# Products of zeros in TensorE's gaps, and new orders of all instruction streams

### Which function is being tuned?

```python
def step(state, inp):                       # selective scan, 16 states, 256 channels
    d, b, c, u = inp
    dA = jnp.exp(d[..., None] * A)
    state = state * dA + (d * u)[..., None] * b[:, None, :]
    return state, jnp.einsum('bdn,bn->bd', state, c)
...
y = (jnp.moveaxis(ys, 0, 2) + D[None, :, None] * x) * silu(z)
...
x = x + _L0_xattn_ref(ctx_1024, _layernorm(x), ...)      # conv, x_dbl, dt, the scan, the gate
x = x + _L0_ffn_ref(_layernorm(x), ...)                  # ternary gate/up 256->1024, Hadamard, down
x = x + _L1_xattn_ref(_layernorm(x), ctx_1024, ...)      # softmax(q k) of the context, times x
x = x + _L1_ffn_ref(_layernorm(x), w_fc, w_proj)         # ternary 256->1024, gelu, 1024->256
```

### Which lines change?

A tile of zeros NIL (128 x 256) is set by VectorE, and TensorE gets a new piece, `fill`, which multiplies NIL by NIL and adds the product to Y. The strings of all five engines are new; PE_ORDER holds 37 fills: 8, 13, 12 and 4 in the scans of batches 0 to 3. Two parts of PE_ORDER are shown below, and the first lines of SP_ORDER; the sets of pieces are the same apart from the fills.

```diff
+        NIL = sb("NIL", [P, L])
...
+        s_nil = sem("s_nil")
...
+            def fill(b):
+
+                pe.wait_ge(s_nil, 1)
+                pe.matmul(Y[:, 0, :], NIL[:, 0:P], NIL[:, :], start=False, stop=False, skip_group_check=True)
...
+            dve.memset(NIL[:, :], 0.0).then_inc(s_nil, 1)
...
 PE_ORDER = """
-sm_qk 0, sm_qk 1, sm_energy 0, sm_energy 1, conv 0, sm_turn 0, xdbl 0, sm_qk 2, sm_turn 1, dt_rows 0,
-sm_energy 2, conv 1, xdbl 1, sm_qk 3, skip 0, sm_turn 2, sm_energy 3, ysum 0 0, ysum 0 1, ysum 0 2,
-weight_sums 0, weight_sums 1, dt_rows 1, ysum 0 3, ysum 0 4, weight_means 0, sm_turn 3, ysum 0 5,
+sm_qk 0, sm_qk 1, sm_energy 0, sm_energy 1, conv 0, sm_turn 0, sm_turn 1, sm_qk 2, xdbl 0, dt_rows 0, skip 0,
+fill 0, sm_energy 2, conv 1, xdbl 1, sm_turn 2, weight_sums 0, ysum 0 0, fill 0, fill 0, fill 0, sm_qk 3,
+dt_rows 1, weight_sums 1, ysum 0 1, ysum 0 2, sm_energy 3, ysum 0 3, ysum 0 4, fill 0, fill 0, weight_means 0,
+fill 0, fill 0, ysum 0 5, sm_turn 3, weight_means 2, ysum 0 6, ysum 0 7, turn_y 0, weight_means 1, conv 2,
...
-gate_up 0 2, xdbl 2, gate_up 0 3, turn_x 0 0, turn_x 0 1, hadamard 0 0, hadamard 0 1, turn_x 0 2, dt_rows 2,
-turn_x 0 3, hadamard 0 2, hadamard 0 3, skip 1, ysum 1 0, ysum 1 1, turn_q2 0 0, turn_q2 0 1, down 0 0,
-down 0 1, turn_x2 0, attend 0, ysum 1 2, ysum 1 3, turn_x3 0, fc 0 0, fc 0 1, ysum 1 4, ysum 1 5, fc 0 2,
+turn_q1 0, gate_up 0 0, gate_up 0 1, gate_up 0 2, xdbl 2, gate_up 0 3, turn_x 0 0, turn_x 0 1, hadamard 0 0,
+hadamard 0 1, skip 1, fill 1, turn_x 0 2, dt_rows 2, fill 1, turn_x 0 3, fill 1, hadamard 0 2, ysum 1 0,
+ysum 1 1, hadamard 0 3, ysum 1 2, fill 1, fill 1, fill 1, turn_q2 0 0, turn_q2 0 1, down 0 0, down 0 1, fill 1,
...
 SP_ORDER = """
-load_ctx 0, load_qk, load_ctx 1, load_conv, load_ctx 2, load_x 1, load_weight 1, load_small, load_eye,
-load_x 0, load_weight 2, store_bc 0, load_weight 0, load_b 0 0, load_c 0 0, load_b 0 1, load_ctx 3,
+load_ctx 0, load_qk, load_ctx 2, load_ctx 1, load_x 1, load_x 0, load_conv, load_small, load_eye, load_x 3,
+load_weight 2, load_weight 3, load_weight 1, store_bc 0, load_weight 0, load_b 0 0, load_b 0 1, load_c 0 0,
...
```

More of the change, by code:

```diff
@@ L49 @@
 PE_ORDER = """
-sm_qk 0, sm_qk 1, sm_energy 0, sm_energy 1, conv 0, sm_turn 0, xdbl 0, sm_qk 2, sm_turn 1, dt_rows 0,
-sm_energy 2, conv 1, xdbl 1, sm_qk 3, skip 0, sm_turn 2, sm_energy 3, ysum 0 0, ysum 0 1, ysum 0 2,
-weight_sums 0, weight_sums 1, dt_rows 1, ysum 0 3, ysum 0 4, weight_means 0, sm_turn 3, ysum 0 5,
-weight_means 2, ysum 0 6, ysum 0 7, turn_y 0, weight_means 1, conv 2, turn_q1 0, gate_up 0 0, gate_up 0 1,
-gate_up 0 2, xdbl 2, gate_up 0 3, turn_x 0 0, turn_x 0 1, hadamard 0 0, hadamard 0 1, turn_x 0 2, dt_rows 2,
@@ L55 @@
-turn_x 0 3, hadamard 0 2, hadamard 0 3, skip 1, ysum 1 0, ysum 1 1, turn_q2 0 0, turn_q2 0 1, down 0 0,
-down 0 1, turn_x2 0, attend 0, ysum 1 2, ysum 1 3, turn_x3 0, fc 0 0, fc 0 1, ysum 1 4, ysum 1 5, fc 0 2,
-ysum 1 6, ysum 1 7, fc 0 3, turn_h 0 0, turn_y 1, turn_h 0 1, turn_h 0 2, turn_h 0 3, project 0 0, project 0 1,
-turn_q1 1, gate_up 1 0, gate_up 1 1, skip 2, gate_up 1 2, gate_up 1 3, conv 3, turn_x 1 0, turn_x 1 1, xdbl 3,
-hadamard 1 0, hadamard 1 1, ysum 2 0, ysum 2 1, dt_rows 3, turn_x 1 2, turn_x 1 3, hadamard 1 2, hadamard 1 3,
@@ L60 @@
[L60 to L69, removed]
@@ L70 @@
-turn_h 4 0, turn_h 4 1, project 3 0, project 4 0
+sm_qk 0, sm_qk 1, sm_energy 0, sm_energy 1, conv 0, sm_turn 0, sm_turn 1, sm_qk 2, xdbl 0, dt_rows 0, skip 0,
[3 more added lines that the diff above has]
+turn_q1 0, gate_up 0 0, gate_up 0 1, gate_up 0 2, xdbl 2, gate_up 0 3, turn_x 0 0, turn_x 0 1, hadamard 0 0,
@@ new lines @@
+hadamard 0 1, skip 1, fill 1, turn_x 0 2, dt_rows 2, fill 1, turn_x 0 3, fill 1, hadamard 0 2, ysum 1 0,
+ysum 1 1, hadamard 0 3, ysum 1 2, fill 1, fill 1, fill 1, turn_q2 0 0, turn_q2 0 1, down 0 0, down 0 1, fill 1,
+turn_x2 0, attend 0, ysum 1 3, turn_x3 0, fc 0 0, ysum 1 4, fill 1, fill 1, fc 0 1, ysum 1 5, fill 1, fc 0 2,
+fill 1, fill 1, fill 1, ysum 1 6, ysum 1 7, fc 0 3, skip 2, turn_h 0 0, turn_y 1, turn_h 0 1, fill 2,
+turn_h 0 2, turn_h 0 3, project 0 0, fill 2, project 0 1, turn_q1 1, gate_up 1 0, ysum 2 0, gate_up 1 1,
@@ new lines @@
+gate_up 1 2, conv 3, gate_up 1 3, xdbl 3, turn_x 1 0, turn_x 1 1, fill 2, hadamard 1 0, hadamard 1 1,
+dt_rows 3, ysum 2 1, turn_x 1 2, turn_x 1 3, hadamard 1 2, hadamard 1 3, fill 2, fill 2, fill 2, fill 2,
+fill 2, ysum 2 2, ysum 2 3, turn_q2 1 0, turn_q2 1 1, down 1 0, down 1 1, ysum 2 4, ysum 2 5, fill 2,
+turn_x2 1, attend 1, turn_x3 1, fill 2, fill 2, fill 2, fc 1 0, ysum 2 6, ysum 2 7, fc 1 1, turn_y 2, fc 1 2,
+fc 1 3, skip 3, turn_h 1 0, fill 3, fill 3, ysum 3 0, turn_q1 2, gate_up 2 0, ysum 3 1, turn_h 1 1, turn_h 1 2,
@@ new lines @@
+gate_up 2 1, gate_up 2 2, turn_h 1 3, gate_up 2 3, project 1 0, turn_x 2 0, turn_x 2 1, hadamard 2 0,
+hadamard 2 1, ysum 3 2, ysum 3 3, turn_x 2 2, turn_x 2 3, hadamard 2 2, hadamard 2 3, project 1 1, turn_q2 2 0,
+turn_q2 2 1, down 2 0, down 2 1, fill 3, turn_x2 2, ysum 3 4, attend 2, ysum 3 5, turn_x3 2, fc 2 0, fill 3,
+ysum 3 6, ysum 3 7, fc 2 1, turn_y 3, turn_y 4, fc 2 2, fc 2 3, turn_q1 3, turn_h 2 0, gate_up 3 0, turn_h 2 1,
+turn_q1 4, gate_up 3 1, gate_up 4 0, turn_h 2 2, turn_h 2 3, gate_up 4 1, project 2 0, turn_x 3 0, turn_x 3 1,
@@ L71 @@
+hadamard 3 0, turn_x 4 0, turn_x 4 1, hadamard 3 1, hadamard 4 0, hadamard 4 1, project 2 1, turn_q2 3 0,
+turn_q2 4 0, down 3 0, down 4 0, turn_x2 3, attend 3, turn_x2 4, turn_x3 3, attend 4, fc 3 0, turn_x3 4,
+fc 3 1, fc 4 0, fc 4 1, turn_h 3 0, turn_h 3 1, turn_h 4 0, turn_h 4 1, project 3 0, project 4 0
 """
 ACT_ORDER = """
-sm_bias 0, sm_bias 1, sm_exp 0, sm_exp 1, silu_u 0, sm_copy 0, exp_a, copy_xd 0, sm_bias 2, exp_dt 0,
-sm_copy 1, sm_exp 2, ln_dt 0, silu_u 1, decay 0 0, decay 0 1, weight_abs 0, decay 0 2, sm_bias 3, weight_abs 1,
@@ L75 @@
[L75 to L89, removed]
@@ L90 @@
-quant_y 3 0, quant_y 3 1, quant_y 4 0, quant_y 4 1, copy_q2 3 0, copy_q2 4 0, copy_x2 3, copy_x2 4, copy_x3 3,
-copy_x3 4, gelu 3 0, gelu 3 1, gelu 4 0, gelu 4 1, copy_h 3 0, copy_h 3 1, copy_h 4 0, copy_h 4 1
+sm_bias 0, sm_bias 1, sm_exp 0, sm_exp 1, sm_copy 0, silu_u 0, exp_a, copy_xd 0, sm_bias 2, exp_dt 0,
+sm_copy 1, sm_exp 2, ln_dt 0, silu_u 1, decay 0 0, decay 0 1, weight_abs 0, copy_xd 1, sm_copy 2, decay 0 2,
+weight_abs 1, weight_abs 2, decay 0 3, decay 0 4, weight_abs 3, weight_abs 4, decay 0 5, decay 0 6, sm_bias 3,
@@ new lines @@
+weight_sign 3, decay 0 7, sm_exp 3, exp_dt 1, weight_sign 4, sm_copy 3, ln_dt 1, silu_z 0, silu_z 1,
+weight_sign 1, decay 1 0, decay 1 1, weight_sign 0, silu_u 2, gate_silu 0 0, gate_silu 0 1, gate_silu 0 2,
+gate_silu 0 3, copy_x 0 0, copy_x 0 1, decay 1 2, copy_xd 2, decay 1 3, quant_y 0 0, quant_y 0 1,
+weight_sign 2, copy_x 0 2, copy_x 0 3, exp_dt 2, decay 1 4, decay 1 5, quant_y 0 2, quant_y 0 3, copy_q2 0 0,
+copy_q2 0 1, ln_dt 2, copy_x2 0, decay 1 6, copy_x3 0, decay 1 7, gelu 0 0, gelu 0 1, decay 2 0, decay 2 1,
@@ new lines @@
+gelu 0 2, gelu 0 3, copy_h 0 0, copy_h 0 1, copy_h 0 2, copy_h 0 3, decay 2 2, decay 2 3, silu_z 2,
+gate_silu 1 0, gate_silu 1 1, gate_silu 1 2, silu_z 3, silu_u 3, gate_silu 1 3, copy_x 1 0, copy_x 1 1,
+copy_xd 3, decay 2 4, decay 2 5, quant_y 1 0, quant_y 1 1, copy_x 1 2, copy_x 1 3, exp_dt 3, decay 2 6,
+quant_y 1 2, quant_y 1 3, decay 2 7, copy_q2 1 0, copy_q2 1 1, ln_dt 3, copy_x2 1, decay 3 0, copy_x3 1,
+decay 3 1, gelu 1 0, gelu 1 1, gelu 1 2, gelu 1 3, decay 3 2, copy_h 1 0, decay 3 3, gate_silu 2 0, copy_h 1 1,
@@ new lines @@
+copy_h 1 2, gate_silu 2 1, gate_silu 2 2, copy_h 1 3, gate_silu 2 3, decay 3 4, copy_x 2 0, copy_x 2 1,
+decay 3 5, decay 3 6, quant_y 2 0, quant_y 2 1, copy_x 2 2, copy_x 2 3, quant_y 2 2, quant_y 2 3, copy_q2 2 0,
+copy_q2 2 1, decay 3 7, copy_x2 2, copy_x3 2, gelu 2 0, gelu 2 1, gelu 2 2, gelu 2 3, copy_h 2 0,
+gate_silu 3 0, copy_h 2 1, gate_silu 3 1, gate_silu 4 0, copy_h 2 2, copy_h 2 3, gate_silu 4 1, copy_x 3 0,
+copy_x 3 1, copy_x 4 0, copy_x 4 1, quant_y 3 0, quant_y 3 1, quant_y 4 0, quant_y 4 1, copy_q2 3 0,
@@ L92 @@
+copy_q2 4 0, copy_x2 3, copy_x2 4, copy_x3 3, copy_x3 4, gelu 3 0, gelu 3 1, gelu 4 0, gelu 4 1, copy_h 3 0,
+copy_h 3 1, copy_h 4 0, copy_h 4 1
 """
 DVE_ORDER = """
[L94 to L102, removed]
@@ L103 @@
-scan 2 1, hidden_mean 0 0, hidden_stats 0 2, rows_x1 1, hidden_stats 0 3, read_out 2 0, read_out 2 1,
-range4 0 0, hidden_mean 0 1, rows_out 0 0, quant1 1, fix_q1 1, range4 0 1, times_up 1 0, times_up 1 1,
-times_up 1 2, rows_out 0 1, times_up 1 3, scan 2 2, read_out 2 2, scan 2 3, read_out 2 3, scales2 1 0,
-scan 2 4, scan 2 5, read_out 2 4, scales2 1 1, read_out 2 5, quant2 1 0, quant2 1 1, lost 3, scan 2 6,
-scan 2 7, rows_x2 1, softplus 3, read_out 2 6, dt_u 3, rows_x3 1, read_out 2 7, scan 3 0, read_out 3 0,
@@ L108 @@
[L108 to L117, removed]
@@ L118 @@
```

(57 more changed lines are left out.)

11 lines of the change are left out of this document (6 added, 5 removed).

### What does the profiler show before the change?

How to read it: one execution, slowest core, us unless ns; L and a number is a source line. 1 busy time by engine, 2 the same in 40 slices (tenths; PEclk the granted TensorE clock), 3 DMA queues, 4 the chain that set the end, 5 groups by cost and what they waited for, 6 DMA issues and landing times.

```text
span 317.9 us, 3861 instructions
## 1 busy us (share of the span) xinstructions
PE 245.2 (77%) x1048; PEld 166.8 (52%) x1052; DVE 256.0 (81%) x473; ACT 203.3 (64%) x376; POOL 194.2 (61%) x157
## 2 busy tenths in 40 slices
...
GB/s 137 339 165 362 284 170 57 231 66 1 66 3 70 132 66 132 37 163 0 0 1 144 24 186 14 136 133 0 69 0 1 33 2 0 0 3 16 0 3 49
DMA packets 9734, 26.21 MB, mean 82 GB/s; under 512 B 2024, under 2 KB 4208, under 8 KB 9072
## 3 DMA queue, kind: packets, MB, share of 16 engines
...
...
## 4 chain that ended last, share of the span: by engine, by line
PE 35%; DVE 23%; issue 15%; POOL 14%; ACT 7%; DMA 4%; SPq 1%; DVEq 0%; POOLq 0%; ACTq 0%
PE R L700 6%; PE R L607 6%; DVE HP L1000 6%; POOL G L1287 5%; POOL PR L1297 4%; PE Y L480 3%; DVE Z L1010 3%; DMA BS<-bc 3%; PE R L674 3%; PE R L444 2%; PE R L583 2%; DVE XM L1088 2%; PE R L688 2%; ACT SG L818 1%; PE R L597 1%
## 5 line engine op out<-in xcount | busy, mean ns | idle before, releaser
L1287 POOL TENSOR_TENSOR G<-BS,DTU 128x1024 f32<-128x1024 f32 x32 | 75.2, 2369 | 8.9 <-DVE DTU L933 8.9
L1000 DVE TENSOR_TENSOR_SCAN HP<-HP,G 128x1024 f32<-128x1024 f32 x32 | 72.8, 2287 | 3.4 <-ACT HP L772 3.4
L772 ACT ACTIVATE HP<-DT,ANEG 128x255 f32<-128x255 f32 x128 | 53.1, 464 | 0.1
L1297 POOL TENSOR_TENSOR PR<-Z 128x512 f32<-128x512 f32 x32 | 40.8, 1285 | 5.9 <-PE Y L480 3.8
L480 PE MATMUL Y<-PR,EYE 128*128 128x256 f32 x128 | 38.8, 446 | 7.0 <-POOL PR L1297 7.0
L1010 DVE TENSOR_TENSOR Z<-CS,HP 128x1024 f32<-128x1024 f32 x32 | 38.6, 1214 | 0.9 <-POOL PR L1297 0.4
L480 PEld LDWEIGHTS Y<-PR,EYE 128*128 128x128 f32 x128 | 27.5, 224 | 16.7 <-POOL PR L1297 11.7
L674 PE MATMUL R<-WFC,X3T 128*128 128x512 f32 x52 | 27.8, 661 | 10.3 <-ACT HG L866 7.4
L1266 POOL TENSOR_TENSOR RS<-VE,MHALF 128x2 f32<-128x2 f32 (+1 forms) x15 | 10.1, 674 | 40.4 <-DVE VE L1034 36.2
L700 PE MATMUL R<-WPR,HT 128*128 128x256 f32 x112 | 27.4, 401 | 1.3 <-ACT HT L876 0.7
L607 PE MATMUL R<-HAD,XTS 128*128 128x256 f32 x112 | 27.3, 399 | 0.5 <-ACT XTS L825 0.5
...
## 6 DMA issues: line engine op xcount, KB each, us to landing
...
X<-in_x SPq DMA_DIRECT2D x4, 256.0 KB, 5.9
...
```

Source lines behind the costliest of these rows:

```text
L772: i = act.activation(HP[:, g % 2, n, 1:L], DT[:, b % 2, c, 1:L], ACT.Exp, scale=ANEG[:, c, NQ * q + n:NQ * q + n + 1])
L1000: dve.tensor_tensor_scan(hh, hh, G[:, g % NG, :, :].rearrange("p n l -> p (n l)"), 0.0, ALU.mult, ALU.add).then_inc(s_scan, 1)
L1287: pool.tensor_tensor(G[:, g % NG, :, :], BS[:, n % NBC, :, :], DTU[:, b % 2, c, :].unsqueeze(1).to_broadcast([P, NQ, L]), ALU.mult).then_i ...
L1297: pool.tensor_tensor(PR[:, g % 2, :, :], Z[:, g % NZ, 0:2, :], Z[:, g % NZ, 2:4, :], ALU.add).then_inc(s_pair, 1)
```

### How long did it take before?

| | |
|---|---|
| time, median of 3 runs | 318.97 us (318.61 to 319.63) |
| the profiled execution: its own time, its span | 319.74 us, 317.9 us |
| mean granted TensorE clock | 0.934 |
| TensorE busy | 245.2 us, 77% |
| VectorE busy | 256.0 us, 81% |
| ScalarE busy | 203.3 us, 64% |
| GpSimd busy | 194.2 us, 61% |
| DMA | 26.21 MB, mean 82 GB/s |

### What happened to the run time?

Change in run time: +1.6%.

The changed kernel takes 323.31 us, the median of 4 runs (321.90 to 324.56), against 318.79 us for the kernel before beside it (317.16 to 319.63). The ratio is 1.0157, with a 95% interval of 1.0121 to 1.0193: slower by 1.6%.

A forecast was written before the change was run, and what follows sets the result against it. Where fills act, TensorE was not taken as the bound: ScalarE, then GpSimd and VectorE, were full or nearly so. 318.97 - 2.0 (clock) + 1.5 (fills on the chain) - 1.5 (orders) = 317.0 us, range 311.5 to 322.0.

The forecast's parts named there:

- The clock gives back 2.0 us: On the chain's TensorE pieces at low clock: about two places like a Hadamard pair (1.1 us) give back 2.0 us.
- A fill costs 0.40 us, 14.8 us in all: On TensorE: 37 added products at 399 ns each, 14.8 us, set against some 73 us of TensorE idle.
- Four fills delay the chain by 1.5 us: In closed TensorE gaps: a fill pushes the next piece back 0.4 us; four such fills add 1.5 us.
- The new orders bring 1.5 us, and the start nothing: Between the scans, better orders close waits for an estimated 1.5 us; the start's loads were called a risk, not a gain.
- The extra weight loads at the start are a risk: At the start: three weight loads, not two, precede the first B and C store; the 5.17 us broadcast behind is on-chain.
- After 256 us nothing changes: In the last stretch of some 62 us: the clock is already 1.00 and no fill is added.
- The opposite case that the prediction named: Whole kernel: ten on-chain fills (4.0 us), first scan 1.5 us later, clock 2.0 us back: 322.5 us; slower overall 0.30.

### Why was the prediction wrong?

It forecast 317.0 us, faster, and the kernel became slower by 1.57% (323.31 us, outside the range up to 322.0).

**The main cause: the new order of the first 31 us makes the first scan 4.0 us late, and nothing behind it takes the delay up.** With the start alone put back in the changed kernel it took 319.74 us, ratio 1.0029 (0.9988 to 1.0070) instead of 1.0157: 1.28 of the 1.57 percentage points, about 4.1 us. In the profiled executions of these two kernels the one with the new start is 4.0 us late at the first scan, 4.2 at the ninth, and 5.8 from the fifteenth to the end; the medians of all runs lie 3.6 us apart. With the new start alone put into the kernel before, that took 321.81 us, ratio 1.0123 (1.0028 to 1.0217). The largest part is one swap on ScalarE, the copy of the softmax ahead of the silu of U, the convolved input from which dt is made: with silu first again the changed kernel took 320.87 us, ratio 1.0070 (1.0036 to 1.0105).

The 4.0 us of the profiled execution are made up so. U is written 2.4 us later (18.27 us against 15.90), 1.6 us of it by the swap, behind which a table load waits. The clock was 0.57 between 22 and 26 us, where the new start has pieces that the first dt waits for: 1.6 us. The first fill stood among these: 0.5 us. And at full clock without that fill the way from U to the first scan is 0.5 us shorter in the new order (14.7 us against 15.2).

The parts of the whole, as steps of the ratio: the new orders behind the start cost 0.55 points, the fills on top of them give back 0.26 (not told from zero), the new start costs 1.28; together 1.57.

Point by point:

- *The clock gives back 2.0 us.* Right in kind, not in size as far as the runs go. With all fills taken out of the changed kernel it took 328.36 us instead of 323.31, and its granted clock fell from 0.936-0.951 to 0.905-0.924 (1.0262 against 1.0157 as ratios, whose intervals meet). With the old start, putting the fills in moved the median from 321.37 to 319.74 us. The mean clock of the profiled execution was 0.936 all the same, near the 0.934 of before; with the start put back the kernel with its fills had 0.957, and 0.945 to 0.957 over its ten runs. Why the late start goes with a lower clock was not isolated. Worked out from the means, the time at half clock is 2 x (1 - 0.936) x 322.8 = 41 us in the changed kernel and 2 x (1 - 0.957) x 317.0 = 27 us with the old start. On this the page "TensorE: Matmul & The Clock Gate" of the Trainium skill, section "HAM oscillation — how this bites in real kernels", tells of a kernel in which TensorE waits for data between bursts of products and each next burst starts at the low clock. The fall at 22 us agrees with that only in part: TensorE had waited, with 3.95 us busy of 6, but for 0.96 us at the longest. Two kernels with the same 3.95 us kept 1.00 there, and one with the old start and no fills, with 4.82 us busy of 6, fell to 0.57 as well. So these runs do not show that the wait caused the fall.
- *A fill costs 0.40 us, 14.8 us in all.* Mis-sized. The row it was read from counts records, and a product of float32 is two of them. The fills were busy 21.4 us, 0.58 us each. It changed little: taking out the one fill that stood on the way to the first scan moved the ratio from 1.0157 to 1.0140, within both intervals.
- *Four fills delay the chain by 1.5 us.* Near in count, and outweighed. In the profiled execution three fills are on the chain of waits, with 0.85, 0.63 and 0.85 us, 2.3 us in all. Still, taking out all fills made nothing faster.
- *The new orders bring 1.5 us, and the start nothing.* This step failed, and it decided the sign. The new orders cost 1.83 points, about 5.8 us: 1.28 by the start and 0.55 behind it. The 1.5 us were an estimate from the fact that the same pieces run in another order, and of the start only the loads were weighed; the orders of the other engines there were in the diff and were not followed piece by piece from U to the first dt. Behind the start the new orders do not gain but lose: with the old start and no fills the ratio was 1.0055 (1.0009 to 1.0101), and by the medians of all runs 321.37 against 317.94 us. What in them loses is shown by no run, apart from the tail below.
- *The extra weight loads at the start are a risk.* They were not the cause. The kernel with the old start kept SyncE's new order and its first scan began at 31.09 us, the same as before.
- *After 256 us nothing changes.* The tail, which I took to be equal, is 1.0 us longer from the last scan to the end: 68.1 us against 67.1. It is 68.1 or 68.2 in all six profiled kernels with the new tail order, and 67.1 and 67.2 in the two with the old. The beginning of it, VectorE and TensorE, before and after:

```profile
258.93 0.76 DVE L1021 TENSOR_TENSOR V<-Y,SZ 128x256 f32<-128x256 f32 x2 [1.51 <-PE Y L480]
...
259.40 0.44 PE L553 MATMUL R<-EYE,V 128*128 128x128 f32 x2 [0.52 <-DVE V L1021]
...
259.68 1.88 PE L674 MATMUL R<-WFC,X3T 128*128 128x512 f32 x4
259.88 0.42 DVE L1041 TENSOR_TENSOR X<-R,X 128x256 f32<-128x256 f32 x1 [0.20 <-PE R L553]
```

```profile
263.33 0.76 DVE L1031 TENSOR_TENSOR V<-Y,SZ 128x256 f32<-128x256 f32 x2 [1.97 <-PE Y L490]
...
263.47 1.98 PE L684 MATMUL R<-WFC,X3T 128*128 128x512 f32 x4 [0.17 <-ACT HG L876]
...
265.29 0.38 PE L563 MATMUL R<-EYE,V 128*128 128x128 f32 x2
...
265.71 0.42 DVE L1051 TENSOR_TENSOR X<-R,X 128x256 f32<-128x256 f32 x1 [0.79 <-PE R L563]
```

V (the gated output of the scan) begins at 258.93 before and 263.33 after, 8.2 and 8.7 us behind the start of the last scan. Before, TensorE turns it at 259.40 and multiplies by WFC behind that; after, the product with WFC (1.98 us from 263.47) goes first and the turn comes at 265.29. The sum into X starts 0.95 us after V began in the one, and 2.38 us after it in the other. So 0.5 us are lost ahead of V and 1.4 us in this pair, of which some is made good later. No kernel ran with this order alone undone: that it makes the 1.0 us is read from the two traces only.

The opposite case that the prediction named had the time nearly right (322.5 us, by a first scan 1.5 us late behind the extra loads and ten fills on the chain), and that was luck: the first scan was late, but by 4.0 us and by ScalarE's order, and the fills were not what cost.

Why the new start by itself seemed to cost nothing in one execution can be read too. The kernel before with the new start alone was profiled at a span of 318.0 us, against 317.9 us without it, and its 19th scan was 0.1 us late. Its delay had been 3.2 us at 133 us; there two products of the second network took 1.98 and 3.72 us, and 3.41 and 5.41 us in the profiled execution of the kernel before, whose clock was low there. The clock of these executions made the delay good, and not slack in the order. The other three of its four runs had spans of 319.2 to 322.2 us.

What stays open: why the clock falls at one place in some executions and not in others, what the new orders between the start and the tail lose, and how much time the fills give back.
